# Three routing tables in place of two, the expert loop entered on four tiles, no idle products ahead of it, and a small clearing between scatters

### Which function is being tuned?

```python
# attention with scores sl[n] + sr[m], then LN
fl = h @ Wl.T; fr = h @ Wr.T                    # 8 heads of 16
sl = sum(leaky(fl) * att_l); sr = sum(leaky(fr) * att_r)
p = softmax(sl[:, :, :, None] + sr[:, :, None, :])
y = h + (p @ fr) @ Wf.T
x = layernorm(h + layernorm(y) * ln_gamma + ln_beta)
# experts: the 2 best of 16 banks for each token
probs = softmax(x @ Wr + br)
topv, topi = top_k(probs, 2)
gate = sum(one_hot(topi) * topv)
h = relu(einsum('bsd,edh->bseh', x, W1) + b1)   # 128 -> 512
y = einsum('bseh,ehm->bsem', h, W2) + b2        # 512 -> 128
out = layernorm(x + einsum('bse,bsem->bsm', gate, y))
```

### Which lines change?

- The fourth chunk of four token tiles becomes two of two, so that there are six chunks. There are three tables: after 10, 12 and 16 token tiles, for columns 0 to 3, 4 to 7 and 8 to 46.
- The fetches of tiles 0 to 3 wait for 20 scatters, those of 4 to 7 for 24, the others for all 32.
- The loop is entered after the second table; the third one's steps stand inside its first tiles on TensorE and VectorE. The scores' exponentials and the gates are put inside too.
- The nine idle products ahead of the loop are gone.
- From chunk 2 on, each scatter of tokens is preceded by a clearing of 128x128 elements by GpSimd, waited for.
- The order of the steps is rearranged on every engine.

```diff
-CHUNKS = ((0, 2), (2, 2), (4, 4), (8, 4), (12, 4))
+CHUNKS = ((0, 2), (2, 2), (4, 4), (8, 2), (10, 2), (12, 4))
 NCH = len(CHUNKS)
-EARLY = NCH - 2
+NR = 3
+EARLY = NCH - NR
 QE = 8
+Q0 = 4
+SPACED_FROM = 2
-IDLE = 9
-TABLE_COLS = ((0, QE), (QE, Q))
+TABLE_COLS = ((0, Q0), (Q0, QE), (QE, Q))
...
         @block.sync
             sp.wait_ge(tiles_ready, 1)
             first_at = [address(q) for q in range(DEPTH)]
-            sp.wait_ge(dispatched[0], 16 * K2 * CHUNKS[NCH - 1][0])
+            sp.wait_ge(dispatched[0], 16 * K2 * CHUNKS[EARLY + 1][0])
             for q, at in enumerate(first_at):
                 sp.dma_start(xg[:, q, :], x_rows[bass.ds(at, P), 0:W]).then_inc(x_in[q], 16)
+            sp.wait_ge(tiles_ready, 2)
+            sp.wait_ge(dispatched[1], 16 * K2 * CHUNKS[EARLY + 1][1])
             for q in range(DEPTH, QE):
                 fetch(q, q % DEPTH)
-            sp.wait_ge(tiles_ready, 2)
-            sp.wait_ge(dispatched[1], 16 * K2 * CHUNKS[NCH - 1][1])
+            sp.wait_ge(tiles_ready, 3)
+            sp.wait_ge(dispatched[2], 16 * K2 * CHUNKS[EARLY + 2][1])
...
         @block.scalar
-            act.wait_ge(exin_ready, 1)
-            nc.scalar.activation(exo[:, :, :], exin[:, :, :], ACT.Exp).then_inc(exo_ready, 1)
...
             def step(q, k, i, part):
                 if known(q) and q == 0:
                     act.wait_ge(by_q_ready, 1)
+                if known(q) and q == Q0 - 1:
+                    act.wait_ge(by_q_ready, 2)
+                if known(q) and q == Q0 + 1:
+                    act.wait_ge(exin_ready, 1)
+                    nc.scalar.activation(exo[:, :, :], exin[:, :, :], ACT.Exp).then_inc(exo_ready, 1)
                 if known(q) and q == QE - 1:
-                    act.wait_ge(by_q_ready, 2)
+                    act.wait_ge(by_q_ready, 3)
                     act.wait_ge(gates_ready, 1)
...
         @block.gpsimd
                 for t in range(t0, t0 + n):
                     for k in range(K2 * t, K2 * (t + 1)):
+                        if c >= SPACED_FROM:
+                            nc.gpsimd.memset(pad_rows[:, 0:D], 0.0).then_inc(spaced, 1)
+                            pool.wait_ge(spaced, k - K2 * CHUNKS[SPACED_FROM][0] + 1)
                         nc.gpsimd.indirect_dma_start(x_rows[:, :],
...
         @block.vector
             def step(q, k, i, part):
-                if known(q) and q == 2:
+                if known(q) and q == 1:
+                    offsets(NR - 1)
+                    rows(NR - 1)
+                if known(q) and q == 3:
+                    tables(NR - 1)
+                if known(q) and q == 4:
+                    scores()
+                if known(q) and q == 6:
                     gates()
+                if known(q) and q == QE - 1:
+                    dve.wait_ge(by_q_ready, 3)
...
         @block.tensor
             pe.wait_ge(w_in, 16 * (E // 2 + 1))
             pe.wait_ge(by_q_ready, 2)
-            for _ in range(IDLE):
-                nc.tensor.matmul(ps_x[:, 0:P], ident, ident, start=True, stop=True)
             turn_x(0, 0, 0)
             up(0, 0)
             turn_x(1, 1, 0)
 
             def step(q, k, i, part):
+                if known(q) and q == 1:
+                    offsets(NR - 1)
+                if known(q) and q == 2:
+                    tables(NR - 1)
+                    rows(NR - 1)
+                if known(q) and q == QE - 1:
+                    pe.wait_ge(by_q_ready, 3)
```

More of the change, by code:

```diff
@@ L81, in shape_constants @@
     put("tile_floor", P * e + P + REGION * p)
-    put("tile", q - QE * (q >= QE))
-    put("tile_rows", P * (q - QE * (q >= QE)))
+    begins = sum(lo * ((q >= lo) & (q < hi)) for lo, hi in TABLE_COLS)
+    put("tile", q - begins)
+    put("tile_rows", P * (q - begins))
     put("first_row", REGION * p + P)
@@ L157, in routed_block @@
         pad_rows = sb("pad_rows", [P, W])
[L158 to L164, removed]
+        cnt = sb("cnt", [E, NR])
+        ntl = sb("ntl", [E, NR])
+        rest = sb("rest", [E, NR])
+        done = sb("done", [E, NR - 1])
+        taken = sb("taken", [E, 1])
+        offs = sb("offs", [E, NR, 2])
+        lead = sb("lead", [E, NR])
+        base_row = sb("base_row", [E, NR])
         last_row = sb("last_row", [E, 1])
-        junk_e = sb("junk_e", [E, 2, E])
+        junk_e = sb("junk_e", [E, NR, E])
         from_q = sb("from_q", [E, Q])
@@ L199, in routed_block @@
         ps_r, ps_l, ps_sr, ps_sl, ps_small = bk[0:2], (bk[7], bk[6], bk[0], bk[1]), bk[2], bk[3], bk[4]
-        ps_chunk = (bk[5], bk[6], bk[0], bk[1], bk[3])
+        ps_chunk = (bk[5], bk[6], bk[0], bk[1], bk[2], bk[3])
         ps_lg, ps_rank = bk[7][:, 0:TC * E], bk[7][:, 128:128 + E * (TC + 1)]
         ps_count = bk[7][:, 128 + E * TC:128 + E * (TC + 1)]
-        ps_table, ps_byq = (bk[4], bk[5]), (bk[2], bk[6])
+        ps_table, ps_byq = (bk[4], bk[4], bk[5]), (bk[6], bk[6], bk[6])
         ps_gate = bk[7][:, 480:480 + E]
@@ L234, in routed_block @@
         slot_ready, pads_ready, pads_out = sem("slot_ready"), sem("pads_ready"), sem("pads_out")
-        dispatched = [sem(f"dispatched{r}") for r in range(2)]
+        spaced = sem("spaced")
+        dispatched = [sem(f"dispatched{r}") for r in range(NR)]
         ntl_ready, off_ready, hot_ready, hot_row_ready, rows_summed, by_q_summed, tiles_ready, by_q_ready, offs_read = (
@@ L427, in turned @@
                 nc.scalar.activation(x1t[:, c % 2, 0:k * P], ps_chunk[c][:, 0:k * P], ACT.Copy).then_inc(x1t_copied, 1)
[L429 to L432, removed]
-            act.wait_ge(exin_ready, 1)
-            nc.scalar.activation(exo[:, :, :], exin[:, :, :], ACT.Exp).then_inc(exo_ready, 1)
+            low(0); low(1); rel(0); rel(1); col_exp(0); low(2); low(3); rel(2); row_exp(0); spread_low(0); dev1(0)
+            col_exp(1); norm1(0); dev1(1); rel(3); norm1(1); dev2(0); turned(0); dev1(2); norm2(0); norm1(2)
+            turned(1); dev2(1); norm2(1); dev2(2); row_exp(1); turned(2); spread_low(1); dev1(3); norm1(3); norm2(2)
+            dev1(4); dev2(3); turned(3); norm1(4); dev1(5); norm2(3); turned(4); norm1(5); dev2(4); norm2(4)
+            turned(5); dev2(5); norm2(5)
             held = [act.alloc_register(f"act_bank{k}") for k in range(2)]
@@ L533, in dispatch @@
                     pool.wait_ge(pads_out, 16)
+                r = max(0, c - EARLY)
                 for t in range(t0, t0 + n):
                     for k in range(K2 * t, K2 * (t + 1)):
+                        if c >= SPACED_FROM:
+                            nc.gpsimd.memset(pad_rows[:, 0:D], 0.0).then_inc(spaced, 1)
+                            pool.wait_ge(spaced, k - K2 * CHUNKS[SPACED_FROM][0] + 1)
                         nc.gpsimd.indirect_dma_start(x_rows[:, :],
                                                      bass.IndirectOffsetOnAxis(ap=slot[:, k:k + 1], axis=0),
-                                                     x1_rows[:, t, :], None).then_inc(dispatched[c // (NCH - 1)], 16)
-            subtract(0); subtract(1); add_beta(0); add_beta(1); add_beta(2); add_beta(3); subtract(2); subtract(3)
-            dispatch(0); dispatch(1); dispatch(2); dispatch(3); dispatch(4)
+                                                     x1_rows[:, t, :], None).then_inc(dispatched[r], 16)
+            add_beta(0); subtract(0); add_beta(1); subtract(1); add_beta(2); add_beta(3); subtract(2); subtract(3)
+            dispatch(0); dispatch(1); dispatch(2); dispatch(3); dispatch(4); dispatch(5)
             for q in range(Q):
@@ L709, in count @@
                 dve.wait_ge(rank_read, EARLY + 1 + r)
-                link(nc.vector.scalar_tensor_tensor(junk_e[:, r, :], views[("full_floor", "tile_floor")[r]][0:E, :],
+                link(nc.vector.scalar_tensor_tensor(junk_e[:, r, :], views["full_floor" if r < NR - 1 else "tile_floor"][0:E, :],
                                                     cnt[:, r:r + 1], ones[0:E, 0:E], ALU.is_lt, ALU.mult,
@@ L715, in count @@
                 else:
-                    nc.vector.tensor_tensor(rest[:, r:r + 1], ntl[:, r:r + 1], done[:, :],
+                    nc.vector.tensor_tensor(rest[:, r:r + 1], ntl[:, r:r + 1], done[:, r - 1:r],
                                             ALU.subtract).then_inc(ntl_ready, 1)
@@ L725, in offsets @@
                 link(nc.vector.tensor_scalar(from_q[:, lo:hi], iota, offs[:, r, 0:1], None, ALU.is_ge))
-                if r == 0:
+                if r < NR - 1:
                     nc.vector.scalar_tensor_tensor(hot[:, lo:hi], iota, offs[:, r, 1:2], from_q[:, lo:hi], ALU.is_lt,
-                                                   ALU.mult, accum_out=done[:, :]).then_inc(hot_ready, 1)
-                    link(nc.vector.scalar_tensor_tensor(base_row[:, r:r + 1], offs[:, r, 0:1], -float(P),
-                                                        views["first_row"][0:E, :], ALU.mult, ALU.add))
+                                                   ALU.mult, accum_out=(done[:, 0:1], taken[:, :])[r]
```

(42 more changed lines are left out.)

### Where does the old version spend its time?

The page is one execution under the profiler, slowest core; times in us unless marked ns, Lnnn a source line. Parts: engine busy times, 40 slices in busy tenths (PEclk is TensorE's granted clock), DMA queues, the critical chain, the costliest instruction groups (busy, mean ns, idle before and its releaser), DMA issues.

```text
span 199.9 us, 4928 instructions
## 1 busy us (share of the span) xinstructions
PE 161.2 (81%) x1128; PEld 139.5 (70%) x1129; DVE 107.8 (54%) x548; ACT 103.2 (52%) x278; POOL 91.4 (46%) x101
## 2 busy tenths in 40 slices
PE   0979968994551066879999999999999999998860
PEld 0337357552541066769999999999999999983860
DVE  0225698678553145045666566565666666630463
ACT  2363685524720030326465777877778777740273
POOL 5069222763777517503454554545545545451000
PEclk9999995558555555679999999999999999999996
DMA  4799999950222204201222212121221221004823
GB/s 149 217 314 254 407 426 418 417 225 22 79 67 72 79 0 123 92 13 43 76 59 72 60 46 70 35 68 56 70 68 47 69 74 53 26 5 99 324 76 131
DMA packets 16382, 25.00 MB, mean 125 GB/s; under 512 B 2753, under 2 KB 12105, under 8 KB 15217
## 3 DMA queue, kind: packets, MB, share of 16 engines
q1 hardware_dynamic: 13040, 19.36, 29.5%
q0 software_dynamic: 3040, 5.26, 7.7%
q10 hardware_dynamic: 288, 0.23, 0.4%
HBM read 17.48 MB, written 8.34 MB: 129 GB/s over the span
## 4 chain that ended last, share of the span: by engine, by line
PE 63%; DVE 14%; DMA 8%; another core or an unknown queue 4%; ACT 3%; issue 3%; POOL 2%; SPq 1%; POOLq 0%; DVEq 0%; ACTq 0%
PE bank L1115 22%; PE bank L1127 21%; PE bank L1103 3%; DMA con<-consts 3%; PE bank L985 3%; DMA w_sb<-y_rows 2%; PE bank L994 2%; PE bank L1018 2%; PE bank L1134 2%; DVE bst L620 2%; ACT h_beta L484 2%; DMA ht_sb<-h_t 2%; PE bank L1075 2%; DVE v_sb L648 1%
## 5 line engine op out<-in xcount | busy, mean ns | idle before, releaser
L547 POOL DMA_INDIRECT y_rows<-yo,dst x47 | 46.2, 983 | 50.7 <-DVE yo L813 30.3
L1115 PE MATMUL bank<-xt,w_now 128*128 128x128 f32 x376 | 51.2, 280 | 1.9 <-DVE xt L797 1.8
L1127 PE MATMUL bank<-w_sb,hid 128*128 x376 | 50.0, 277 | 0.0
L1115 PEld LDWEIGHTS bank<-xt,w_now 128*128 128x128 f32 x376 | 46.4, 194 | 2.7 <-DVE xt L797 2.0
L1127 PEld LDWEIGHTS bank<-w_sb,hid 128*128 128x128 f32 x376 | 46.3, 194 | 0.0
L448 ACT ACTIVATE hid<-bank,by_q 128x128 f32<-128x128 f32 x94 | 29.4, 363 | 29.6 <-PE bank L1115 29.5
L536 POOL DMA_INDIRECT x_rows<-x_rows,slot x32 | 31.7, 991 | 25.1 <-DVE slot L700 10.2
L803 DVE TENSOR_SCALAR hid<-bank,by_q 128x128 f32<-128x128 f32 x94 | 30.3, 347 | 4.5 <-PE bank L1115 3.6
L443 ACT ACTIVATE w_now<-w_sb 128x512 f32 x47 | 29.4, 627 | 2.1 <-issue 1.9
L813 DVE TENSOR_TENSOR yo<-bank,b_sb 128x128 f32<-128x128 f32 x47 | 13.7, 292 | 29.7 <-PE bank L1127 18.6
L797 DVE COPY xt<-bank 128x128 f32<-128x128 f32 x47 | 13.3, 284 | 6.3 <-PE bank L1103 5.4
(11 more groups left out here) (150 smaller groups left out, 205.8 us busy)
## 6 DMA issues: line engine op xcount, KB each, us to landing
w_sb<-w SPq DMA_DIRECT2D x8, 1024.0 KB
xg<-x_rows SPq DMA_DIRECT2D x47, 65.0 KB
w_sb<-y_rows SPq DMA_DIRECT2D x3, 512.0 KB, 5.8
x_rows<-pad_rows SPq DMA_DIRECT2D x1, 1040.0 KB, 7.8
ht_sb<-h_t SPq DMA_DIRECT2D x4, 256.0 KB, 4.0
h_sb<-h SPq DMA_DIRECT2D x4, 256.0 KB, 5.4
b_sb<-b SPq DMA_DIRECT2D x1, 1024.0 KB
out<-h_beta SPq DMA_DIRECT2D x3, 256.0 KB, 2.0
```

Source lines behind the costliest of these rows:

```text
L547: nc.gpsimd.indirect_dma_start(y_rows[:, :], bass.IndirectOffsetOnAxis(ap=dst[:, q:q + 1], axis=0), yo[:, q % DEPTH, :], None, bounds_chec ...
L1115: ins = nc.tensor.matmul(ps_h[half][:, (c % 2) * P:(c % 2 + 1) * P], w1_now[:, k % 2, c * P:(c + 1) * P], xt[:, k % 2, :], start=True, sto ...
L1127: ins = nc.tensor.matmul(ps_y[k % 2][:, 0:D], hid[:, k % 2, c, :], w2_sb[:, bass.ds(e * F + c * P, P)], start=c == 0, stop=c == FC - 1)
```

### How long did it take before?

| | us |
|---|---|
| median of 3 runs (200.69 to 202.92) | 202.75 |
| profiled execution, its own time | 201.79 |
| its span | 199.9 |
| TensorE busy | 161.2 (81%) |
| VectorE busy | 107.8 (54%) |
| ScalarE busy | 103.2 (52%) |
| GpSimd busy | 91.4 (46%) |
| mean granted TensorE clock | 0.855 |

### Did it help?

The kernel now needs 2.6% less time.

| | before | after |
|---|---|---|
| median, us (10 runs each) | 202.69 | 197.18 |
| lowest to highest | 200.69 to 203.89 | 195.98 to 199.05 |
| profiled execution, us | 201.79 | 195.72 |
| its span | 199.9 | 193.9 |
| mean granted clock | 0.855 | 0.868 |

The ratio of the times is 0.974, with an interval of 0.970 to 0.978: faster by 5.5 us.

What follows compares the result with a forecast made beforehand. VectorE's chain, held up during GpSimd's unbroken scatters, was taken to bound the kernel where the change acts, TensorE the loop. A gain of 12 us less 2, 3 and 1 given back nets 6: 202.8 - 6 = 196.8 us, range 192.5 to 201.5.

Steps and rivals of the forecast that it cites:

- The clearings let VectorE through: Ahead of the expert loop: small clearings between GpSimd's scatters let VectorE through and give back the 4.3 us it stood.
- a gain of 12 at the loop's entry: Loop entry: 12.6 us off the chain would open it at 71.3; held back by scatters to 72 from 83.9, gain 12.
- Moving the large table into the loop and leaving the idle products out: Ahead of the loop: the large table's 4.15 us move into the loop, and 4.15 us of idle products go.
- the scatters did not hold it until 72: Loop entry: scatter 20 ends at about 66, lands, and is fetched by about 72, holding the entry back a little.
- The 6 us given back: Estimated losses: 2 us for a granted clock near 0.50, 3 us for the large table and waits, 1 us for a chunk.
- the scenario for a slower kernel: In the loop: output scatters queue, the fifth tile's sum waits 4 us, VectorE is held up another 3.3 us; 204 us.
- The extra chunk at 1 us: One more chunk's small operations were estimated to give back 1 us of the gain.
- The scatters' period: GpSimd's 24 spaced scatters from 47.71 on: 1.56 us each, 1.31 plus 0.25 for the clearing, ending only at 85.
- the feared 4 us of waiting for a free buffer: In the loop: output scatters queue behind the spaced scatters on GpSimd, so the fifth tile's sum waits 4 us.

### Why was the prediction right, and which of its steps were not?

The time forecast was 196.8 us and 197.2 was measured. The main cause of the gain is the clearings between GpSimd's scatters, which end long stretches in which VectorE stood idle ahead of the expert loop (stands): put alone into the kernel before they gain 7.4 us by the medians, and with them taken out of the changed kernel nothing of its 5.5 us is left. The prediction had the mechanism of the clearings right and the way that the gain is made up wrong; that the sum came out within 0.4 us is partly luck.

**The clearings let VectorE through: right, and they are the main cause, but mis-sized.** I gave them 4.3 us, the longest stand, of a gain of 12 at the loop's entry. Put alone into the kernel before, they end the second table 9.36 us sooner (the idle products start at 70.41 instead of 79.77) and shorten the span of the profiled execution by 9.3 us; that kernel took 194.0 us where 201.4 was measured for the kernel before beside it. Taken out of the changed kernel, they leave 203.5 us against the same 201.4, and nothing of the gain. The stands ahead of the table were several, and I counted the last. VectorE's timeline in the kernel before:

```profile
59.89 0.14 DVE L714 COPY rest<-ntl 16x1 f32<-16x1 f32 x1 [1.95 <-remote]
62.06 0.66 DVE L668 SCALAR_TENSOR_TENSOR lg<-bank,rstd,par 128x16 f32<-128x16 f32 x4 [2.02 <-remote]
...
64.21 0.09 DVE L676 MATCH_VALUE_LOAD topi<-top,lg 128x8 f32 x1 [1.06 <-DVE top L673]
...
69.17 0.29 DVE L680 TENSOR_TENSOR pick<-con,topi 128x128 f32<-128x128 f32 x1 [4.28 <-remote]
```

Together they are 9.3 us. With the clearings alone no stand without a named releaser is over 0.91 us.

**Moving the large table into the loop and leaving the idle products out bring 8.3 us at the entry: 7.4 there, and no gain shown at the end.** With both put back into the changed kernel the loop opens at 76.27 instead of 68.87. Together with the 9.4 us of the clearings, less the 1.9 us of the extra chunk below, that is the 14.9 us by which the change opened its loop sooner, where I had 12; the scatters did not hold it until 72, as the twentieth ended at 65.1 and the first tile was fetched by 68.7. With the table's steps alone put back ahead of the loop, which then opens 4.1 us later, the kernel took 195.8 us, and with the idle products alone back 195.3. The whole change took 197.2, but beside a kernel before that took 1.3 us longer: each against its own, the gains are 5.5, 6.0 and 5.5 us. So neither part shows any gain.

**The 6 us given back: the right causes, mis-sized.** At the entry the change was 14.9 us ahead of the kernel before (83.74 - 68.87), at the tenth output scatter 6.5: 8.4 us given back inside the loop, where the sum had 5 (2 for the clock, 3 for the table and its waits) and 1 for the extra chunk. I had named the lower clock, the wait for the large table inside the loop and, in the scenario for a slower kernel, that VectorE would be held up in the loop as it was ahead of it. All three are in the trace: a granted clock of 0.51 at the opening, 2.17 us of TensorE idle before the table, and VectorE idle without a named releaser for 3.20, 1.07 and 3.18 us. What I had not seen is that they follow from one another: the first two of these stands delay the table's steps on VectorE, TensorE waits for them, the mean clock is 0.60 between 80 and 86 us, and a tile's two products then take 1.91 and 1.92 us instead of 1.06. With the table ahead of the loop and the idle products back, the clock is 1.00 from 80 to 92 us. That order is read from the traces; no run removes the stands in the loop alone.

**The extra chunk at 1 us: nearer to 2.** With the table ahead and the idle products back, what is left of the change beside the clearings are six chunks, three tables and the order; its loop opens 1.9 us later than with the clearings alone (76.27 against 74.39). Which of the three costs it no run tells.

**The scatters' period: 1.56 us forecast, 1.48 measured.** The clearing and its wait took the place of the 0.30 us between two scatters and were not added to them in full. So the scatters ended at 82.8, not 85, and the output scatters queued behind them for less time: the feared 4 us of waiting for a free buffer does not show as a wait of its own.

So errors offset each other. By the spans of the profiled executions, the clearings give 9.3 us where I had 4.3, and the rest of the change, net of what it gives back, costs 3.3 us (190.6 to 193.9) where I had it gain 1.7 (6 net, less 4.3). By the medians, each against the kernel before beside it, the clearings give 7.4 us and the rest costs 1.9; without clearings the rest costs 2.1 (203.5 against 201.4). The ranges overlap in the second case and the ratios of the clearings alone (0.972) and of the whole change (0.974) are alike, so no gain of the rest shows either way, and that it costs some 2 us is likely, not shown.

### What carries over to other kernels?

Where one engine issues indirect DMAs in an unbroken row, look whether another stands with no releaser that the profile names, and try a few tenths of a microsecond between the DMAs first: here that gained 7.4 us by the medians (9.3 by the spans of the profiled executions) and made each scatter 0.2 us longer. An earlier start of a paced loop is worth only what its first tiles can keep; compare a mark some tiles in, not the entry. And when several parts are changed together, measure each alone: here a single part of the change gave at least as much as the whole.

### What did the runs show of the hardware?

A clearing of 128x128 elements between GpSimd's scatters ends VectorE's long stands ahead of the loop; putting it in and taking it out both show this. The stands begin only after the row of scatters has lasted a while. In the kernel before, with 1.28 us from scatter to scatter, VectorE's first stand of over 1.5 us begins at 57.9, after 8 scatters of the long row; in the changed kernel without clearings, at 1.27 us, at 58.9, after 9; with one column cleared, at 1.36 us, at 66.2, after 15; and in the changed kernel, at 1.48 us, at 74.5, after 19. With the clearings alone, at 1.47 us, 24 scatters bring none over 0.91 us, so the spacing is not all of it. It looks like a backlog that grows where scatters are issued faster than something can take them, and it would fit that the expert loop, which scatters about every 1.9 us, shows no such stand once it runs. That is argued from these counts, not shown: no record says what VectorE waits for, and no run had a gap of the same length without the clearing's writes. Code loading does not fit, since no packet of the instruction queues falls into the stand from 64.9 to 69.2 us of the kernel before.

The Trainium skill, SBUF — State Buffer, section "SBUF: two separate sides", says that VectorE and GpSimd share a pair of ports as an exclusive lock, taken for a whole instruction by a GpSimd operation or by a VectorE operation in a two-port mode or, against a GpSimd operation that reads SBUF, with two SBUF inputs. That the two engines are in each other's way agrees with the trace. But a scatter's record lasts 0.97 us, while the longest stands last 3.2 to 5.6 us, over several of them with gaps in between, and they come ahead of operations that read PSUM as well, so a lock held for single instructions does not account for their length.

The clock fell in the changed kernel's loop after TensorE had been idle for 2.17 us and had then run the large table's products on 16 rows: it was 1.00 until 81 us and 0.50 between 82 and 88 us. The full products there (82.73 and 84.44 us) took 1.9 us for eight records, where 1.06 is usual at 1.00.
